# A graph network on one core: relation one-hots in a ring of three, compared with fp16 numbers in SBUF, and couples in two sets of banks

### What is the reference?

```python
def rgcn_conv(x, src, dst, etype, W, root, bias):
    n = x.shape[0]
    seg = dst * R + etype
    agg = jax.ops.segment_sum(x[src], seg, num_segments=n * R)
    cnt = jax.ops.segment_sum(jnp.ones((src.shape[0],), x.dtype), seg, num_segments=n * R)
    agg = jnp.where(cnt[:, None] > 0, agg / jnp.maximum(cnt, 1.0)[:, None], 0.0)
    return jnp.einsum('nrd,rdk->nk', agg.reshape(n, R, -1), W) + x @ root + bias
...
x = _layernorm(x + sage2(relu(sage1(x))))
h = jnp.concatenate([x, node_emb[node_type]], axis=-1)
h = relu(rgcn1(h)); h = relu(rgcn2(h)); h = relu(rgcn3(h))
x = _layernorm(x + h)
```

### What was edited?

The ring of one-hots has three batches in place of two, and a batch is made three half ticks ahead of its first couple. The numbers that `rel_hot` is compared with are copied once to SBUF as fp16, which moves `table_halves` to another place and adds waits for earlier stores ahead of that copy and ahead of ScalarE's part of the second convolution. Couples use the two sets of two banks in turn.

```diff
@@ -80,6 +80,7 @@
 STAGES = CHUNKS_DENSE * DENSE_COLS // STAGE_NODES
 CHUNK_STAGES = DENSE_COLS // STAGE_NODES
 REL_BATCHES = DENSE_PAIRS // BATCH
+HOT_RING = 3
 COUPLES = DENSE_PAIRS // 2
 STAGE_COUPLES = STAGE_PAIRS // 2
 EMB_ROWS = (RELATIONS + 1) * NODE_TYPES
@@ -335,12 +336,14 @@
             ring_end, ("type_scaled", [EMB_AT + EMB_ROWS, RELATIONS, WINDOW], f32),
             ("types_in", [NODE_TYPES, 2, WINDOW], i32), ("node_hot", [NODE_TYPES, WINDOW], f32))
         (lo_dense_hot, rel_hot, stage), stage_end = lay(
-            types_end, ("lo_dense_hot", [P, 2, BATCH, P], bf16), ("rel_hot", [P, 2, BATCH, REL_COLS], bf16),
+            types_end, ("lo_dense_hot", [P, HOT_RING, BATCH, P], bf16), ("rel_hot", [P, HOT_RING, BATCH, REL_COLS], bf16),
             ("stage", [P, 2, RELATIONS * NODE_TILES, STAGE_NODES], f8))
-        (table_halves, first_x1), first_x1_end = lay(stage_end, ("table_halves", [P, 2, RELATIONS * DENSE_ROW], f32r), ("first_x1", [P, 2, WINDOW], f32))
-        (lo_dense, rel_dense), rel_dense_end = lay(CODES, ("lo_dense", [P, DENSE_PAIRS], f32), ("rel_dense", [P, DENSE_PAIRS], f32))
+        (first_x1,), first_x1_end = lay(stage_end, ("first_x1", [P, 2, WINDOW], f32))
+        (lo_dense, rel_dense, table_halves), rel_dense_end = lay(
+            CODES, ("lo_dense", [P, DENSE_PAIRS], f32), ("rel_dense", [P, DENSE_PAIRS], f32), ("table_halves", [P, 2, RELATIONS * DENSE_ROW], f32r))
+        (iota_rel,), _ = lay(rel_dense_end, ("iota_rel", [P, REL_COLS], f16))
         (iota_rel_i,), iota_rel_end = lay(types_end + 2048, ("iota_rel_i", [P, REL_COLS], i32))
-        assert first_x1_end <= CODES and rel_dense_end <= CODES + NODES_PADDED * 4
+        assert first_x1_end <= CODES and rel_dense_end + REL_COLS * 2 <= HOT
 
 
         PIECE_BYTES, LOT_BYTES = PIECE_TILES * DENSE_ROW * 4, LOT_TILES * DENSE_COLS * 4
@@ -1257,15 +1260,15 @@
         FIRST_CUT = 3 * P
 
         REL_TICK = 2
+        HOT_LEAD = 3
         BUILD_HALVES = PLANS[0].half_ticks - 2 * (REL_TICK + 1) - 4
         couple_half = lambda j: 2 * (REL_TICK + 1) + j * BUILD_HALVES // COUPLES
         couples_at, batches_at = {}, {}
         for j in range(COUPLES + 3):
             couples_at.setdefault(couple_half(j), []).append(j)
         for b in range(REL_BATCHES):
-            batches_at.setdefault(couple_half(2 * b) - 1, []).append(b)
-        assert BATCH == 4 and couple_half(COUPLES + 2) < PLANS[0].half_ticks and all(couple_half(2 * b - 3) < couple_half(2 * b) - 1 for b in range(2, REL_BATCHES))
-        iota_rel = bank[5][:, 0:REL_COLS]
+            batches_at.setdefault(max(0, couple_half(2 * b) - HOT_LEAD), []).append(b)
+        assert BATCH == 4 and couple_half(COUPLES + 2) < PLANS[0].half_ticks and all(couple_half(2 * (b - HOT_RING) + 1) < couple_half(2 * b) - HOT_LEAD for b in range(HOT_RING, REL_BATCHES))
         emb_all, typed_all = emb_1[EMB_AT:EMB_AT + EMB_ROWS, 0:WIDE], type_scaled[EMB_AT:EMB_AT + EMB_ROWS, 0, :]
         WINDOWS_1, FINS_2, FINS_3 = PLANS[0].windows, len(PLANS[1].fins), len(PLANS[2].fins)
         assert PLANS[2].fins[-1] == ("chunk", 2 * CHUNKS_DENSE - 1)
@@ -1485,10 +1488,10 @@
                 b, m = divmod(2 * j, BATCH)
                 if m == 0:
                     pe.wait_ge(rel_hot_made, b + 1)
-                if j:
-                    pe.wait_ge(rel_evicted, j)
+                if j >= 2:
+                    pe.wait_ge(rel_evicted, j - 1)
                 for q in range(2):
-                    mm = pe.matmul(couple_banks[0][:, q, 0:REL_COLS], lo_dense_hot[:, b % 2, m + q, :], rel_hot[:, b % 2, m + q, :], start=True, stop=True)
+                    mm = pe.matmul(couple_banks[j % 2][:, q, 0:REL_COLS], lo_dense_hot[:, b % HOT_RING, m + q, :], rel_hot[:, b % HOT_RING, m + q, :], start=True, stop=True)
                 mm.then_inc(rel_psum, 1)
 
             def dense(v, step):
@@ -1614,7 +1617,7 @@
             act.wait_ge(rel_psum, j + 1)
             if m == 0 and u >= 2:
                 act.wait_ge(stage_out[u % 2], 16 * SLICES * (u // 2))
-            from_banks = couple_banks[0][:, :, 0:REL_COLS].rearrange("p q (c d) -> p c q d", d=2)
+            from_banks = couple_banks[j % 2][:, :, 0:REL_COLS].rearrange("p q (c d) -> p c q d", d=2)
             to = stage[:, u % 2, :, 4 * m:4 * m + 4].rearrange("p c (q d) -> p c q d", q=2)
             act.copy(to, from_banks, saturate=False).then_inc(rel_evicted, 1)
 
@@ -1710,9 +1713,12 @@
 
             for v in range(CONVS):
                 plan = PLANS[v]
+                if v == 0:
+                    act.wait_ge(x1_spilled, 16 * CHUNKS)
                 if v == 1:
-                    act.wait_ge(x1_spilled, 16 * CHUNKS)
                     act.wait_ge(window_psum, WINDOWS_1)
+                    for n in range(2):
+                        act.wait_ge(rows_out[n], 32 * TILES_OUT[n])
                 for half in range(plan.end):
                     if v == 0:
                         for j in couples_at.get(half, []):
@@ -1739,12 +1745,12 @@
                                   group_code[:, g * GROUP:(g + 1) * GROUP, :].unsqueeze(2).broadcast_to(shape), ALU.is_equal).then_inc(group_hot_made, 1)
 
             def dense_onehots(b):
-                if b >= 2:
-                    vec.wait_ge(rel_psum, (b - 1) * BATCH // 2)
+                if b >= HOT_RING:
+                    vec.wait_ge(rel_psum, (b - HOT_RING + 1) * BATCH // 2)
                 for m in range(BATCH):
 
-                    vec.tensor_scalar(lo_dense_hot[:, b % 2, m, :], iota16[:, :], lo_dense[:, b * BATCH + m:b * BATCH + m + 1], None, ALU.is_equal)
-                    op = vec.tensor_scalar(rel_hot[:, b % 2, m, :], iota_rel, rel_dense[:, b * BATCH + m:b * BATCH + m + 1], None, ALU.is_equal)
+                    vec.tensor_scalar(lo_dense_hot[:, b % HOT_RING, m, :], iota16[:, :], lo_dense[:, b * BATCH + m:b * BATCH + m + 1], None, ALU.is_equal)
+                    op = vec.tensor_scalar(rel_hot[:, b % HOT_RING, m, :], iota_rel[:, :], rel_dense[:, b * BATCH + m:b * BATCH + m + 1], None, ALU.is_equal)
                 op.then_inc(rel_hot_made, 1)
 
             def add(v, g):
@@ -1907,7 +1913,10 @@
             vec.memset(node_hot[:, :], 0.0)
             step(vec.memset(ring[:, :, :], 0.0))
             vec.wait_ge(iota_rel_made, SLICES)
-            step(vec.tensor_copy(iota_rel, iota_rel_i[:, :]))
+            vec.wait_ge(x1_spilled, 16 * CHUNKS)
+            for n in range(2):
+                vec.wait_ge(typed_out[n], 16 * len(range(n, CHUNKS, 2)))
+            step(vec.tensor_copy(iota_rel[:, :], iota_rel_i[:, :]))
             vec.wait_ge(rgcn_in, 80)
             for i in range(LEAD):
                 onehots(i)
```

### What did one profiled run look like?

One profiled execution on the slowest core, in us unless ns is written; L12 is line 12 of the kernel. 1 busy time (PEld: TensorE's weight loads), 2 busy tenths in 40 slices (PEclk: granted clock), 3 DMA queues, 4 the chain that ended last, 5 costly groups with the idle time before them and its releaser, 6 DMA issues.

```text
span 6246.7 us, 86461 instructions
## 1 busy us (share of the span) xinstructions
PE 4715.3 (75%) x30196; PEld 3245.2 (52%) x30196; DVE 3276.6 (52%) x7852; ACT 3215.2 (51%) x4502; POOL 3085.5 (49%) x3114
## 2 busy tenths in 40 slices
PE   2789899965555655665555565558999997999999
PEld 1566666633333333333333333336777775777777
DVE  5888851147777677676767767751122222222212
ACT  2566630013333333333333333327998897888887
POOL 5000000046556555555555555536777774777775
PEclk6799999976766667776777777668999998999999
DMA  3223326644344444444444444446777776666665
GB/s 87 112 113 124 134 113 240 225 128 125 104 142 120 108 129 122 113 131 115 117 119 135 117 126 133 113 119 225 259 259 254 226 254 220 208 209 210 210 209 163
DMA packets 629486, 994.44 MB, mean 159 GB/s; under 512 B 359122, under 2 KB 511324, under 8 KB 625212
## 3 DMA queue, kind: packets, MB, share of 16 engines
q1 hardware_dynamic: 159412, 552.80, 25.2%
q0 software_dynamic: 146944, 302.80, 17.8%
q10 hardware_dynamic: 322696, 133.28, 7.9%
HBM read 715.99 MB, written 272.14 MB: 158 GB/s over the span
## 4 chain that ended last, share of the span: by engine, by line
PE 46%; DVE 18%; ACT 4%; issue 3%; ACTq 2%; DMA 2%; SPq 1%; DVEq 1%; POOL 0%; POOLq 0%
PE couple_bank L1509 25%; DVE rel_hot L1747 9%; PE bank L1475 8%; PE couple_bank L1491 6%; DVE lo_dense_hot L1746 3%; ACT stage L1619 3%; ACTq L1630 2%; PE bank L1533 2%; PE bank L1557 2%; DVE ring L1760 2%; PE bank L1479 1%; SPq L1380 1%; DVE ring L1808 1%; DMA slices<-relations_d 1%; DVE scaled L1801 1%
## 5 line engine op out<-in xcount | busy, mean ns | idle before, releaser
L1460 POOL DMA_INDIRECT messages<-table,src_rows x2320 | 2314.4, 998 | 1557.1 <-PE bank L1479 809.4
L1297 ACT CAST lots<-slices 128x1024 fp32r<-128x1024 fp8e4 (+1 forms) x1750 | 1674.2, 1027 | 258.7 <-PE couple_bank L1509 221.2
L1619 ACT CAST stage<-couple_bank 128x980 fp8e4<-128x980 f32 x896 | 875.2, 977 | 1752.3 <-PE couple_bank L1491 1635.3
L1509 PE MATMUL couple_bank<-lots,pieces 128*128 128x512 f32 x6860 | 1714.6, 403 | 15.8 <-ACT lots L1297 15.6
L1491 PE MATMUL couple_bank<-rel_hot,lo_dense_hot 128*128 128x490 bf16 x1792 | 742.3, 508 | 953.8 <-DVE rel_hot L1747 561.0
L1509 PEld LDWEIGHTS couple_bank<-lots,pieces 128*128 128x128 f32 x6860 | 1256.7, 189 | 324.2 <-ACT lots L1297 55.7
L1747 DVE TENSOR_SCALAR rel_hot<-couple_bank,rel_dense 128x490 bf16<-128x490 f32 x1792 | 1297.6, 724 | 0.0
L1762 DVE TENSOR_TENSOR ring<-ring,bank 128x120 f32 x354 | 99.1, 280 | 1462.8 <-PE bank L1475 1459.7
L1460 POOL DMA_INDIRECT messages<-table,rel_rows x708 | 686.2, 969 | 337.7 <-issue 170.8
L1475 PEld LDWEIGHTS bank<-group_hot,messages 128*128 128x128 bf16 x9084 | 663.0, 116 | 305.5 <-issue 269.1
L1491 PEld LDWEIGHTS couple_bank<-rel_hot,lo_dense_hot 128*128 128x128 bf16 x1792 | 139.6, 114 | 1310.8 <-DVE rel_hot L1747 804.5
(11 more groups left out here) (270 smaller groups left out, 3976.8 us busy)
## 6 DMA issues: line engine op xcount, KB each, us to landing
slices<-relations_d SPq DMA_DIRECT2D x210, 768.0 KB
relations_d<-stage ACTq DMA_DIRECT2D x336, 240.0 KB
adjacency_d<-adjacency SPq DMA_DIRECT2D x15, 4704.0 KB, 14.5
adjacency<-adjacency_d SPq DMA_DIRECT2D x15, 4704.0 KB, 15.0
slices<-relations_d SPq DMA_DIRECT2D x70, 832.0 KB
pieces<-dense SPq DMA_DIRECT2D x42, 896.0 KB, 10.8
messages<-table,src_rows POOLq DMA_INDIRECT x2320
dense<-table_halves SPq DMA_DIRECT2D x49, 640.0 KB, 4.7
```

Source lines behind the costliest of these rows:

```text
L1297: return copy(to, of_slice[:, :, first:end, :])
L1460: pool.indirect_dma_start(messages[:, i % MESSAGES, t, 0:ROWS[v]], None, GATHERED[v], bass.IndirectOffsetOnAxis(ap=rows[:, e:e + 1], axis= ...
L1509: mm = pe.matmul(bank[DENSE_BANKS[K % 2]][:, 0:DENSE_COLS], pieces[M % PIECE_RING][:, tile % PIECE_TILES, half * P:(half + 1) * P], lots[l ...
L1619: act.copy(to, from_banks, saturate=False).then_inc(rel_evicted, 1)
```

### How fast was the old version?

| | us |
|---|---|
| time, median of 3 (lowest, highest) | 6246.66 (6242.98, 6257.98) |
| the profiled execution: time | 6248.51 |
| its span | 6246.7 |
| TensorE matmul busy over the span | 4715.3 (75%) |
| VectorE busy over the span | 3276.6 (52%) |
| ScalarE busy over the span | 3215.2 (51%) |
| GpSimd busy over the span | 3085.5 (49%) |
| from 2000 to 2500 us: TensorE, VectorE, ScalarE, GpSimd busy | 297.44, 344.77, 171.50, 279.44 |
| from 2000 to 2500 us: granted TensorE clock | 0.67 |

### What happened to the run time?

The edit saved 6.3% of the run time.

| | before | after |
|---|---|---|
| time, median, us | 6250.65 | 5853.07 (5848.6 to 5858.7) |
| ratio to before, 95% interval | 1 | 0.9365 (0.9348 to 0.9381) |
| span of the profiled execution, us | 6246.7 | 5852.6 |
| VectorE busy, us | 3276.6 | 2641.3 |
| GpSimd busy, us | 3085.5 | 3199.7 |

The kernel became 6.35% faster. All of it lies in the first relational convolution: from its first gather to the first gather of the second convolution it took 2915.7 us before (1318.7 to 4234.4) and 2517.4 after (1320.0 to 3837.4), 398.3 less, while the spans differ by 394.1.

The account below looks back on a forecast made before the run. Gathers were taken as the floor, 1612 at 1.26 us, 2036 us against 2874 at today's pace; with window finishes still stalling them, about 40% of 806 us, 320 us, comes off, giving 5925 us, range 5770 to 6100.

Parts of the forecast that it names:

- Compare: VectorE's 490-column relation compares in the first relational convolution: 370 ns in place of 724, 1745 of them saving some 620 us.
- TensorE's waits for one-hots and evictions, 931 us: First relational convolution: 547.7 us for VectorE's one-hots and 383.6 for ScalarE's evictions, removed by two bank sets and longer lead.
- first: First saving listed: VectorE time in the first relational convolution, some 620 us from faster fp16 compares.
- second: Second saving listed: the two TensorE waits in the first relational convolution, 931 us together.
- about 40% of the 806 us: 320 us: Part of GpSimd's wait for TensorE's group sums taken back; unchanged window finishes still stall gathers, whose ring is three groups.
- A term that the sum had at zero: Gather lengthening in the first relational convolution: the floor kept 1.26 us each, 2036 us for 1612.
- The strongest way to a slower kernel: Fast compares hold up GpSimd through shared SBUF: gathers 1.56 plus 0.26 us, kernel about 6305 us; slower 0.05.
- The gather that it started from: One gather of 1.56 us, said to run during VectorE's packed compares, its neighbour taking 0.96.
- The small waits for stores: Added waits at VectorE's start and ScalarE's entry into the second convolution: small, as other engines await those stores there anyway.

### Why was the prediction right, and which terms were mis-sized?

The main cause: before the change the first relational convolution was paced by handovers between VectorE, TensorE and ScalarE, during which GpSimd's gathers stood still; the change shortened the handovers until the gathers themselves set the pace. GpSimd's wait for TensorE fell from 809.1 to 264.5 us, and TensorE now waits 517.1 us for gathered messages. Halving the gathers of the changed kernel took 511 us off it, to 5341.6 us, which shows where the pace now comes from. One contribution is not separated: at the higher granted clock (0.75 in place of 0.67 from 2000 to 2500 us) TensorE was busy 1502.8 us in this convolution (from 1370 us on) in place of 1667.0, with as many matmuls; what that alone is worth no run shows.

- The forecast was 5925 us in a range of 5770 to 6100; 5853 was measured. That the gathers were not the limit but the next floor was right.
- Compare: sized at 370 ns from the lines of two other fp16 compares, measured 363, and VectorE lost 635 us of busy time over the whole kernel where some 620 were expected.
- TensorE's waits for one-hots and evictions, 931 us, were to vanish. They fell to 139 us (1400 to 3750 us), but not as time: 517 us came back as waits for messages. How little each part counts by itself at this floor was seen by undoing one at a time. Going back to one set of banks cost some 50 us (5900.2), going back to a lead of one half tick nothing that could be told from zero (5860.2), and a compare of 507 ns nothing (5849.3). Alone, the faster compare took the kernel to 5930.1 us and the ring of three with the lead of three half ticks, by themselves, to 5983.1. So the forecast's "first" and "second" are not two savings to be added.
- The mis-sized term is the last one, "about 40% of the 806 us: 320 us", a share that no row gave; it stood on the window finishes, which were to "stay as they are" and stall the gathers. The wait for TensorE fell by 545 us, 67%. Taking each gather's wait from the timelines of both kernels (1400 to 4200 and 1400 to 3750 us), gathers that start 15 to 50 us after a window's scaling begins waited 512 of the 806 us before and 262 after, all others 294 before and 2 after. So the waits between the finishes went entirely, about the forecast's 320, and the finishes did not stay as they are: they hold the gathers up for half as long. Why they hold them up less, no run isolates.
- A term that the sum had at zero stands against it: the gathers became longer, 1007 to 1072 ns in the mean from 1400 to 3750 us, 112 us in all. Another 49 us of issue gaps, each as long as before, came out from under the waits. The two mis-sizings have opposite signs, so that the forecast lies only 72 us from the measured time is in part luck.
- The strongest way to a slower kernel (VectorE's packed compares stretch every gather to 1560 ns) went the right way and had about an eighth of its size. The gather that it started from was misread: in the kernel before, the one of 1.56 us ran under an fp32 subtraction of 0.82 us (`table_rows`) and one compare of 0.40 us (`group_hot`), and its neighbour of 0.96 us ran under the compares of the build.
- The small waits for stores at the start and at the entry of the second convolution cost nothing to be seen: the first gather of this stage starts at 1318.7 us before and 1320.0 after, and the wait ahead of the second convolution's first gather is 59.4 us in place of 71.5.

VectorE in the kernel before beside those two gathers (the gathers start at 2203.80 and 2205.06 us), start, length, instruction:

```profile
2203.86 0.25 DVE L1746 TENSOR_SCALAR lo_dense_hot<-iota,lo_dense 128x128 bf16<-128x128 f16 x1
2204.02 0.72 DVE L1747 TENSOR_SCALAR rel_hot<-couple_bank,rel_dense 128x490 bf16<-128x490 f32 x1
2204.66 0.82 DVE L1825 TENSOR_TENSOR table_rows<-rest_w,table_rows 128x640 bf16<-128x640 f32 x1
2205.39 0.40 DVE L1737 TENSOR_TENSOR group_hot<-iota,group_code 128x480 bf16<-128x480 f16 x1
```

### What carries over to other kernels?

When no engine is busy all the time in a stage, look for the next floor (here four gathers of 1.36 us a group) before adding up waits: that floor, not the sum of the waits, bounds what a shorter handover can bring, and several parts of one change may each buy the same time. Once the floor is reached, undoing a single part tells only whether it is needed beside the others; each part alone tells what it brings. The waits of the engine in the middle are no guide to the time: between 1400 and 3750 us TensorE waited 656, 660, 654 and 593 us in all for messages, evictions and one-hots in the changed kernel, with the short lead, with one set of banks and with the slower compare, and the times are 5853, 5860, 5900 and 5849 us. What accounts for the gain is the engine that sets the new floor: its wait for TensorE (809.1 to 264.5 us) together with the length of its own gathers (1007 to 1072 ns).

### What did the runs show of the hardware?

GpSimd's gathers are stretched by some VectorE instructions, the fp16 compares of 490 columns among them. Timeline of the kernel after, start, length, instruction:

```profile
2201.40 0.24 DVE L1752 TENSOR_SCALAR lo_dense_hot<-iota,lo_dense 128x128 bf16<-128x128 f16 x1
2201.56 0.34 DVE L1753 TENSOR_SCALAR rel_hot<-iota_rel,rel_dense 128x490 bf16<-128x490 f16 x1
2201.59 1.31 POOL L1463 DMA_INDIRECT messages<-table,src_rows  x1 [0.30 <-issue]
...
2201.98 0.34 DVE L1753 TENSOR_SCALAR rel_hot<-iota_rel,rel_dense 128x490 bf16<-128x490 f16 x1
...
2202.40 0.34 DVE L1753 TENSOR_SCALAR rel_hot<-iota_rel,rel_dense 128x490 bf16<-128x490 f16 x1
...
2203.20 1.11 POOL L1463 DMA_INDIRECT messages<-table,src_rows  x1 [0.30 <-issue]
...
2204.61 0.96 POOL L1463 DMA_INDIRECT messages<-table,src_rows  x1 [0.30 <-issue]
...
2205.88 0.96 POOL L1463 DMA_INDIRECT messages<-table,src_rows  x1 [0.30 <-issue]
2207.14 0.96 POOL L1463 DMA_INDIRECT messages<-table,src_rows  x1 [0.30 <-issue]
...
2209.14 0.40 DVE L1766 TENSOR_TENSOR ring<-ring,bank 128x240 f32 x1 [5.66 <-PE bank L1482]
```

Between 2203.5 and 2209.1 us VectorE is idle (5.66 us ahead of its last line), and the gathers that start then take 0.96 us; under the compares one takes 1.31. The mean gather from 1400 to 3750 us is 1007 ns before and 1017 with the ring and the lead alone, both with fp32 numbers in PSUM, 1036 with fp16 numbers spaced two apart, and 1072 after the change and with the compare alone; with half of the gathers, beside the same compare, it is 1162, so the compare is not the only thing that sets it. Gather by gather, from the timelines of four kernels (from 1400 us on, to 4200 before and to 3750 in the others), those that overlap both compares of the build and nothing else on VectorE:

| | gathers | mean, us | longest, us |
|---|---|---|---|
| before | 568 | 0.96 | 1.02 |
| ring and lead alone | 677 | 0.96 | 1.03 |
| compare alone | 264 | 1.03 | 1.38 |
| after | 275 | 1.04 | 1.38 |

The 402 gathers of the kernel after that overlap nothing take 0.97 us at most. The 128-column fp16 compare runs in all four kernels, so the stretch comes with the 490-column one reading fp16 numbers from SBUF. The longest single gathers, up to 5.2 us before and 5.5 after, lie under the fp32 multiplications of a window's scaling.

The Trainium skill, page "SBUF — State Buffer", section "SBUF: two separate sides", says by way of explanation that a GpSimd-issued DMA can't write its descriptors while a VectorE instruction in a two-port mode holds the port pair that both share. The trace agrees in direction for the 490-column fp16 compare: 0.35 us on a gather among the lines shown, 65 ns in the mean. The 128-column one, also fp16 from SBUF, stretched none of the 568 gathers in the first row of the table. That the port is the reason no run here isolates.

An fp16 operand read two elements apart is compared slower, 507 ns against 363 for 490 columns, but still faster than the 724 of fp32 numbers from PSUM; the type and the place were not changed one at a time. The Trainium skill, page "VectorE: DVE Perf Modes", section "What auto-detection actually checks", puts the fastest mode under two conditions, every tensor 16-bit with a step of one and source and destination both in SBUF, and a middle one under the second alone. The three measured times stand in that order; which mode ran, the trace does not show.

TensorE's granted clock from 2000 to 2500 us was 0.67 before, 0.75 after and 0.85 with half of the gathers, while TensorE's busy time in that stretch was 297, 306 and 336 us; a relation matmul of 490 columns took 507, 463 and 401 ns in the three.
